# Row numbers copied for the scatter, nested conditional rounds and four fillers in a decoder layer with routed experts

## What was changed

Three edits. The row numbers are copied in `result` from `row_at` into `row_used`, which the scatter reads in the loop rounds, and `tags` no longer waits for a scatter. The conditional rounds are nested: round i + 1 stands in the taken branch of round i, and a zero flag moves the semaphores of all rounds that are left in one branch. Before the experts `keep_busy` runs four matmuls where it ran one.

```diff
+        row_used = r.take([P, 2], U32)
...
         def may_run(on, eng, i, body, counts):
+            if i == PAIRS:
+                return
             flag = on.alloc_register(f"run_{i}_{on.engine.name}")
             on.reg_load(flag, run[0:1, i - SURE:i - SURE + 1])
             with eng.If_ne(flag, 0):
                 body(i)
+                may_run(on, eng, i + 1, body, counts)
             with eng.If_eq(flag, 0):
-                for s, before_round, step in counts(i):
-                    eng.wait_ge(s, before_round)
-                    eng.sem_inc(s, step)
+                for skipped in range(i, PAIRS):
+                    for s, before_round, step in counts(skipped):
+                        eng.wait_ge(s, before_round)
+                        eng.sem_inc(s, step)
...
-            for i in range(SURE, PAIRS):
-                may_run(nc.sync, sp, i, round_sp, lambda i: (
+            may_run(nc.sync, sp, SURE, round_sp, lambda i: (
...
-                add_result((n - 1) % 2, n, row_at[:, (n - 1) % 2:(n - 1) % 2 + 1], sums_set)
+                add_result((n - 1) % 2, n, row_used[:, (n - 1) % 2:(n - 1) % 2 + 1], sums_set)
...
-            def tags(buf, n, tile, rows_read=None, taken=None):
+            def tags(buf, n, tile, rows_read=None):
                 if rows_read is not None:
-                    dve.wait_ge(sums_set, 16 * taken)
                     dve.wait_ge(y_ready, rows_read)
...
-            def result(buf, n, landed, added=None):
+            def result(buf, n, landed, added=None, keep_rows=True):
                 dve.wait_ge(y_ps, n)
                 dve.wait_ge(b2_landed[buf], landed)
                 dve.wait_ge(tag_ready, n)
                 if added is not None:
                     dve.wait_ge(sums_set, added)
+                if keep_rows:
+                    nc.vector.tensor_copy(row_used[:, buf:buf + 1], row_at[:, buf:buf + 1])
...
                     result(1 - o, 2 * i + (o + 2), 16 * i + 16 * (o + 1),
-                           None if first and o == 0 or may_be_skipped else 32 * i + 16 * o)
+                           None if first and o == 0 or may_be_skipped else 32 * i + 16 * o, not may_be_skipped)
...
-            result(1, SLOT_TILES - 1, 16 * (PAIRS + 1))
-            result(0, SLOT_TILES, 16 * (PAIRS + 2))
+            result(1, SLOT_TILES - 1, 16 * (PAIRS + 1), keep_rows=False)
+            result(0, SLOT_TILES, 16 * (PAIRS + 2), keep_rows=False)
...
-            keep_busy(1, 4, sgw_sb[:, :, 0:D])
+            keep_busy(4, 4, sgw_sb[:, :, 0:D])
```

More of the change, by code:

```diff
@@ L648, in _ @@
                 round_sp(i)
-            for i in range(SURE, PAIRS):
-                may_run(nc.sync, sp, i, round_sp, lambda i: (
-                    (xs_landed[0], 16 * (i + 2), 16), (xs_landed[1], 16 * (i + 1), 16),
-                    (w1_landed[0], 16 * (i + 2), 16), (w1_landed[1], 16 * (i + 1), 16),
-                    (b2_landed[0], 16 * (i + 1), 16), (b2_landed[1], 16 * (i + 1), 16)))
+            may_run(nc.sync, sp, SURE, round_sp, lambda i: (
+                (xs_landed[0], 16 * (i + 2), 16), (xs_landed[1], 16 * (i + 1), 16),
+                (w1_landed[0], 16 * (i + 2), 16), (w1_landed[1], 16 * (i + 1), 16),
+                (b2_landed[0], 16 * (i + 1), 16), (b2_landed[1], 16 * (i + 1), 16)))
             final = nc.sync.value_load(last_tile[0:1, 0:1], min_val=2 * SURE + 2, max_val=SLOT_TILES - 1)
@@ L982, in _ @@
                 round_act(i)
-            for i in range(SURE, PAIRS):
-                may_run(nc.scalar, act, i, round_act, lambda i: ((xs_ready, 2 * i + 3, 2), (h_act, 2 * i + 2, 2)))
+            may_run(nc.scalar, act, SURE, round_act, lambda i: ((xs_ready, 2 * i + 3, 2), (h_act, 2 * i + 2, 2)))
             activate(0, SLOT_TILES, SLOT_TILES - 2)
@@ L1600, in round_dve @@
                     dve.wait_ge(xs_ps, 2 * i + (o + 3))
-                    tags(o, 2 * i + (o + 3), bass.ds(2 * i + (o + 2), 1), 2 * i + (o + 1),
-                         min(2 * i + (o + 1), 2 * SURE + 1) if may_be_skipped else 2 * i + (o + 1))
+                    tags(o, 2 * i + (o + 3), bass.ds(2 * i + (o + 2), 1), 2 * i + (o + 1))
                     if may_be_skipped:
@@ L1619, in _ @@
                 round_dve(i)
[L1620 to L1624, removed]
+            may_run(nc.vector, dve, SURE, lambda i: round_dve(i, may_be_skipped=True), lambda i: (
+                (row_copied, 2 * (i - SURE), 2),
+                (b1_ready, 2 * i + 2, 2), (y_ready, 2 * i + 1, 2),
+                (tag_half, 2 * i + 2, 2), (tag_ready, 2 * i + 2, 2), (y_sum, 2 * i + 1, 2)))
             final = nc.vector.value_load(last_tile[0:1, 0:1], min_val=2 * SURE + 2, max_val=SLOT_TILES - 1)
@@ L1627, in _ @@
             dve.wait_ge(xs_ps, SLOT_TILES)
-            tags(0, SLOT_TILES, bass.ds(final, 1), SLOT_TILES - 2, 2 * SURE + 1)
+            tags(0, SLOT_TILES, bass.ds(final, 1), SLOT_TILES - 2)
             dve.wait_ge(cond_set, 16 * 2 * (PAIRS - SURE))
-            result(1, SLOT_TILES - 1, 16 * (PAIRS + 1))
-            result(0, SLOT_TILES, 16 * (PAIRS + 2))
+            result(1, SLOT_TILES - 1, 16 * (PAIRS + 1), keep_rows=False)
+            result(0, SLOT_TILES, 16 * (PAIRS + 2), keep_rows=False)
             link(nc.vector.memset(out_eps[:, :], 4e-5))
@@ L2225, in _ @@
                 round_pe(i)
-            for i in range(SURE, PAIRS):
-                may_run(nc.tensor, pe, i, round_pe, lambda i: (
-                    (xs_ps, 2 * i + 3, 2), (h_ps, 4 * i + 4, 4), (y_ps, 2 * i + 1, 2)))
+            may_run(nc.tensor, pe, SURE, round_pe, lambda i: (
+                (xs_ps, 2 * i + 3, 2), (h_ps, 4 * i + 4, 4), (y_ps, 2 * i + 1, 2)))
             final = nc.tensor.value_load(last_tile[0:1, 0:1], min_val=2 * SURE + 2, max_val=SLOT_TILES - 1)
```

## The program it belongs to

```
x = x + attn(layernorm(x))                      # 16 heads, 1024 keys
x = x + xattn(layernorm(x), ctx, mask)          # 77 context rows
x = x + ffn(layernorm(x))

ffn(flat):                                      # flat: 2048 x 256
    probs = softmax(flat @ gate_W)              # 8 experts
    w, idx = top_k(probs, 2);  w = w / w.sum()
    out = 0.5 * gelu(flat @ shared_W + shared_b)
    for e in range(8):                          # hidden size 1024
        h = gelu(flat @ W1[e] + b1[e])
        out = out + combine[:, e:e+1] * (h @ W2[e] + b2[e])
    return layernorm(out) * gamma + beta
```

## Baseline

| | |
|---|---|
| median of 3 runs | 822.92 us (822.54, 822.92, 827.99) |
| the profiled execution's own time | 828.17 us |
| its span in the profile | 826.3 us |
| PE busy | 734.2 us, 89% |
| ACT busy | 443.5 us, 54% |
| DVE busy | 288.7 us, 35% |
| POOL busy | 146.9 us, 18% |
| L1568, tags: idle of DVE before it, put down to the scatter's landing | 176.3 us |
| L2190, layer 1: 32 matmuls a tile, 35 tiles | 136.3 us busy |
| L2202, layer 2: 16 matmuls a tile, 35 tiles | 128.8 us busy |

### Profiler output for the unedited kernel

How to read it: one execution, slowest core, us unless ns; L and a number is a source line. 1 busy time by engine, 2 the same in 40 slices (tenths; PEclk the granted TensorE clock), 3 DMA queues, 4 the chain that set the end, 5 groups by cost and what they waited for, 6 DMA issues and landing times. The chain is left out here.

```text
span 826.3 us, 19146 instructions
## 1 busy us (share of the span) xinstructions
PE 734.2 (89%) x7234; PEld 478.5 (58%) x7235; DVE 288.7 (35%) x979; ACT 443.5 (54%) x759; POOL 146.9 (18%) x140
## 2 busy tenths in 40 slices
PE   5978999999999999999988988999999999999720
PEld 2444445454444444445544567988888888888620
DVE  5871221110255354587555540121121212121126
ACT  2747889887889898656544333323323232323214
POOL 2110051010000000200023250433212121212414
PEclk9998999999999999999989899999999999999875
DMA  9567939950203303030345946566656565656543
GB/s 213 153 216 201 309 104 321 288 178 2 80 13 88 86 14 98 3 111 1 122 141 174 330 174 241 161 162 188 179 170 194 155 190 159 193 157 203 118 114 102
DMA packets 83857, 126.22 MB, mean 153 GB/s; under 512 B 11090, under 2 KB 69740, under 8 KB 81450
## 3 DMA queue, kind: packets, MB, share of 16 engines
q1 hardware_dynamic: 76248, 114.26, 45.2%
q0 software_dynamic: 7536, 10.95, 6.3%
HBM read 82.85 MB, written 42.33 MB: 151 GB/s over the span
## 5 line engine op out<-in xcount | busy, mean ns | idle before, releaser
L844 ACT ACTIVATE arena<-ps 128x1024 f32<-128x1024 f32 x256 | 241.2, 1034 | 34.8 <-PE ps L1860 34.6
L1860 PE MATMUL ps<-arena 99*32 99x512 bf16 x2048 | 161.6, 387 | 3.5 <-issue 2.5
L1837 PE MATMUL ps<-arena 128*32 128x256 f32 x2048 | 158.9, 381 | 0.4 <-issue 0.4
L2190 PE MATMUL ps<-arena 128*128 128x128 f32 x1120 | 136.3, 281 | 14.6 <-issue 8.9
L2190 PEld LDWEIGHTS ps<-arena 128*128 128x128 f32 x1120 | 131.3, 196 | 25.4 <-issue 14.4
L2202 PE MATMUL ps<-arena,xh_tag 128*128 x560 | 128.8, 383 | 1.2 <-DVE arena L1584 1.2
L955 ACT COPY arena<-ps 128x256 f32<-128x256 f32 x35 | 13.0, 372 | 189.1 <-issue 125.4
L2202 PEld LDWEIGHTS ps<-arena,xh_tag 128*128 128x128 f32 x560 | 103.5, 190 | 16.1 <-issue 1.6
L748 POOL DMA_INDIRECT sums_by_row<-arena x39 | 60.2, 1543 | 230.9 <-DVE arena L1584 229.6
L1837 PEld LDWEIGHTS ps<-arena 128*32 128x32 f32 x2048 | 64.7, 111 | 53.3 <-issue 3.0
L966 ACT ACTIVATE xh_tag<-ps,arena 128x128 f32<-128x128 f32 x280 | 76.3, 391 | 11.3 <-PE ps L2190 11.3
(11 more groups left out here) (248 smaller groups left out, 746.1 us busy)
## 6 DMA issues: line engine op xcount, KB each, us to landing
arena<-in_L_ffn_W SPq DMA_DIRECT2D x43, 1024.0 KB, 5.7
rows_by_expert<-arena SPq DMA_DIRECT2D x9, 1950.0 KB, 15.0
arena<-q_parts SPq DMA_DIRECT2D x90, 128.0 KB, 2.6
arena<-k_parts SPq DMA_DIRECT2D x42, 128.0 KB
q_parts<-arena SPq DMA_DIRECT2D x12, 384.0 KB, 2.5
arena<-rows_by_expert SPq DMA_DIRECT2D x35, 130.0 KB
arena<-in_L_ffn_b SPq DMA_DIRECT2D x35, 128.0 KB, 4.8
k_parts<-arena SPq DMA_DIRECT2D x8, 384.0 KB, 2.5
```

What stands on the lines that cost most here:

```text
L844: nc.scalar.activation(probs_of(stage, h), ps[:, 2 * (u % 2):2 * (u % 2) + 2, :].rearrange("p a n -> p (a n)"), ACT.Exp, scale=float(D) ** ...
L1837: last = nc.tensor.matmul(ps[32 * h:32 * h + 32, 4 + half, at:at + 256], v_grp[n % 2][:, kt, h, :], probs_of(stage, h)[:, 256 * part:256 * ...
L1860: last = nc.tensor.matmul(ps[c:c + 32, 2 * (u % 2) + half, :], k_stk[buf][:, h, P * st + c:P * st + c + 32], q_stk[buf][:, h, 512 * half:5 ...
L2190: last = nc.tensor.matmul(ps[:, 4 * buf + half, P * c:P * (c + 1)], w1_buf[:, buf, k, at:at + P], xs_t[:, buf, k, :], start=(k == 0), stop ...
```

## On the chip

The kernel now needs 3.3% less time.

| | before | after |
|---|---|---|
| median, ten runs each | 824.99 us (822.54 to 828.32) | 798.55 us (795.65 to 801.42) |
| profiled execution's own time | 828.17 us | 800.31 us |
| its span | 826.3 us | 798.4 us |

The ratio is 0.967, with a 95% interval of 0.9645 to 0.9698: 26.4 us less.

The account below looks back on a forecast made before the run. The prediction took the expert loop to be bound by a ring of waits through the scatter-add, not by TensorE. Gains of 21 (loop) + 1 (fillers) + 1.5 (nested rounds) = 23.5 us gave 800 us, 792 to 811 at 8 in 10.

Parts of the forecast that it names:

- The gain in the loop: Expert loop, 31 tiles: from 8.04 us a tile to TensorE's pace of 7.24 us; 24.8 us at most, 21 counted.
- 3.8 us held back for new waits: Expert loop: the prediction named 24.8 us as the most to gain and counted only 21 us.
- The landing: Mid-loop scatter-add: about 6.1 us from issue to landing, used for the loop both before and after the change.
- ring of waits: Mid-loop: scatter, landing, tags, result, next scatter; one turn 8.34 us, about 6.1 to landing and 2.2 behind it.
- 6.1 us and a short hand-over fit into 7.24 us: Loop after the change: scatters still go one after another, yet fit TensorE's tile time, so TensorE sets the pace.
- the way to no gain: Loop: chained scatters slow to about 7.7 us as w1 loads overlap differently; time near 820 us; within 1% given 0.07.
- The fillers: Wait before the experts: three more fillers shorten the first tile's layer 1 from 5.25 us to under 4; about 1 us.
- The nested rounds: After the last conditional round: one flag load and jump fewer take 1.5 us off; waits on conditional scatters stay.

## Afterwards

### Why the prediction was right, and where its reasons were not

23.5 us less were forecast, 26.4 us came. The main cause: before the change the tags of a tile waited for the landing of the last scatter-add, the loads of the next rows and of the 1 MB `W1` waited for the tags, and TensorE waited for these loads. Without that wait the 31 tiles from the third to the 34th take 224.60 us, where they took 249.16 us. With the wait alone put back they took 250.58 us; with the copied row numbers and the freed tags as the only change they took 224.59 us.

- **The gain in the loop: 21 us forecast, 24.8 us named as its limit; 24.56 us came.** The prediction put a tile at 8.04 us before and said that TensorE would set the pace at 7.24 us after. That held from the third to the 34th tile: TensorE shows no idle time in 196 us of the loop. The 3.8 us held back for new waits were not needed.
- **The landing was taken as fixed at about 6.1 us; that step was wrong, harmlessly.** It was 5.8 us in the median before and 3.9 us after. What makes it long is the load of `W1` issued just ahead of the scatter: 0.8 us ahead before the change (627.96 against 628.74), 2.1 us behind after it. Loading `W1` ahead of the tags while the tags kept their wait brought the landing to 3.8 us and the time to 804.24 us. So the old loop was not slow by its ring of waits alone. With a landing of 3.9 us and the 2.2 us that tags, result and hand-over took before, a turn of the ring would take 6.1 us, by an estimate from these rows, and hide behind TensorE's 7.24 us. The loop was slow because the ring also placed the load, and the load lengthened the ring.
- **"6.1 us and a short hand-over fit into 7.24 us" was right.** With `W1` loaded late and no wait in the tags, the landing was 5.9 us and the 31 tiles still took 224.59 us. That run also comes nearest to the way to no gain that was named, landings of about 7.7 us from another overlap: its worst single one was 7.2 us, and nothing was lost. Landings of 7.7 us throughout came in no run.
- **The fillers: 1 us forecast, 1.41 us less from the first to the third tile.** Layer 1 of the first tile took 3.84 us, where it took 5.25 us. Before, TensorE ran nothing for 2.9 us ahead of the first tile, and over the first 2.8 us of that block the granted clock was 0.50, its lower level of 1.2 GHz; it ended the block at 1.00 (2.4 GHz). With four fillers TensorE ran on until the first transposes, and the clock was 1.00 throughout. With one filler and the tags freed the stretch took 14.27 us.
- **The nested rounds: 1.5 us forecast, for one flag load and jump fewer; no such gain found.** The stretch from the 34th to the last tile did shrink, by 1.59 us, but it is as short (11.50 us) with the rounds in a row and the tags freed. It was 14.44 us with nested rounds and the tags' wait, and 13.68 us with nested rounds and `W1` loaded late. So it follows the loads: `W1` for the last tile was issued 1.9 to 2.3 us behind the start of the 34th tile's layer 1 before and in those two runs, and 3.3 us ahead of it in the kernel after and with the rounds in a row. The size of the forecast came out by luck. The one jump that nesting leaves is a long one: 3.80 us on TensorE after the change, 5.00 and 6.00 us in the two nested runs with late loads. With the rounds in a row the longest jump took 2.27 us before, with late loads, and 0.43 us with early ones. Why a jump takes longer beside late loads is not shown.

By the Trainium skill, DMA: Bandwidth & Descriptors, section "Issuing engines are not separate DMA queues", DMAs started by ScalarE, SyncE or GpSimd run on the same 16 DMA engines and interleave. The traces agree that the two share: GpSimd's scatter landed 2 us later when SyncE's load went 0.5 to 0.8 us ahead of it (5.8 to 5.9 us against 3.8 to 3.9 us). They show little interleaving with the load ahead, as the packets below tell.

### What to carry to other kernels

When a buffer's reuse makes a short operation wait for a slow transfer, look at what is issued behind that operation: here a load of 1 MB hung on tags of 0.6 us, and its place made the transfer that the tags waited for slower. A small copy of what the transfer still reads takes the wait away; moving the load ahead of the wait took most of the time away as well. A latency read in a ring of waits can be a result of the ring, as the 5.8 us here, so it need not stay when the ring is cut.

### What the runs showed of the hardware

The longer landing is not time in the scatter's own packets. From 560 to 720 us the packets of the scatter's queue took this share of 16 engines' time, after (22 to 23 scatters) and then with `W1` loaded late (as many):

```profile
q0 software_dynamic: 3168, 2.88, 16.8%
```
```profile
q0 software_dynamic: 3168, 2.88, 11.6%
```

For the same 3168 packets the kernel with the shorter landing (3.9 against 6.0 us in this stretch) spent more packet time, 0.168 x 160 x 16 = 430 us against 297 us. The start of the packets shows where the time goes. In the kernel before, the scatter issued at 620.40 had no packet until 624.30 and all its 144 packets by 626.60. In the kernel after, the scatter issued at 603.12 had none until 605.20 and all 144 by 607.40. Mid-loop, the first packet came 3.9 to 4.8 us after the issue before the change and 2.1 us after the issue after it. With `W1` loaded late, half a microsecond ahead of the scatter, it came after 4.2 to 4.5 us, when the load, which landed 4.9 us after its own issue, was about done. So with `W1` shortly ahead the scatter waits before its packets start, and with `W1` behind the packets of both run side by side, and those of the scatter take longer each (430 / 3168 = 0.14 us against 0.09 us). To be ahead is not enough: for the fourth to the eighth tile the kernel after issued `W1` 3.3 to 3.6 us ahead of the scatter, and the first packet came after 2.1 us there too. Why a load holds back the scatter's packets is not shown.
